# Second feed-forward: nine product buffers, later weighing and down products, and a pause of GpSimd during routing

## The diff under test

The ring of the second feed-forward grows from five to nine buffers; the four added ones lie in the tile `pair`, which attention used, so the product of chunk 5 also waits for attention's last transposition. Weighing moves from one chunk behind to two, the down products from three behind to four. Before it weighs chunks 5, 14 and 23, GpSimd waits until the routing weights of the next batch are made (`routed`, set at the end of r4). The front of the top-1 mixture for the first three batches starts one chunk later; for the first two, the rest of it and the dispatch move by one chunk as well.

```diff
--- before.py
+++ after.py
@@ -240,6 +240,7 @@
         L0_LATER = [(-4, "S"), (-3, "A"), (1, "T"), (3, "R"), (3, "r0"), (4, "r1"), (4, "r2"), (5, "r3"), (5, "r4"),
                     (7, "W")]
         QUIET = {3: 2, NK + 1: 3, 2 * NK + 4: 4}
+        QUIET_1 = {NK * b + 5: B + b + 2 for b in range(B - 1)}
         L1_LATER = [(2, "T"), (4, "R"), (5, "r0"), (5, "r1"), (6, "r2"), (6, "r3"), (7, "r4"),
                     (8, "W")]
         L1_FRONT = [(0, "S"), (2, "A"), (3, "T"), (4, "R1"), (5, "m1"), (6, "C"), (7, "m2"), (7, "m3")]
@@ -275,14 +276,15 @@
 
         def weighs_at(s, i):
             if s:
-                return [i - 1] if 1 <= i <= NF else []
+                return [i - 2] if 2 <= i < NF else [NF - 1 - n for n in reversed(range(2))] if i == NF else []
             first = {0: [0], 9: [1], 10: [2, 3], 11: [4, 5], 12: [6, 7], 13: [8, 9], 15: [10, 11], 16: [12, 13], 17: [14, 15],
                      18: [16, 17], 20: [18], NF: [NF - 2, NF - 1]}
             return first.get(i, [i - 2] if 21 <= i < NF else [])
 
         def downs_at(s, i):
             if s:
-                return [i - 3] if 3 <= i < NF + 1 else [NF - 2, NF - 1] if i == NF + 1 else []
+                last = range(NF - 4, NF)
+                return [i - 4] if 4 <= i < NF else {NF: last[:-2], NF + 1: last[-2:]}.get(i, [])
             first = {2: [0], 10: [1, 2], 11: [3, 4], 12: [5, 6], 13: [7], 14: [8], 16: [9, 10], 17: [11, 12], 18: [13, 14],
                      19: [15, 16], 20: [17], NF: [NF - 4, NF - 3], NF + 1: [NF - 2, NF - 1]}
             return first.get(i, [i - 4] if 22 <= i < NF else [])
@@ -295,11 +297,12 @@
             put(key, i + (1 if key == "f1" else 3), "A", ST_F1, b)
         for b in range(B - 1):
             later = b < B - 2
-            front("f1", NK * b + 12, ST_M0, b, [(0, "S"), (1, "A"), (3, "T"), (4 + later, "R1"), (5 + later, "m1"), (6 + later, "C"),
-                                                (6 + later, "m2")])
-            side.setdefault(("f1", NK * b + 19 + later), []).insert(0, ("m3", ST_M0, b))
+            late = 1 if later else 0
+            front("f1", NK * b + 12, ST_M0, b, [(1, "S"), (1 + 1, "A"), (3 + late, "T"), (4 + later + late, "R1"), (5 + later + late, "m1"),
+                                                (6 + later + late, "C"), (6 + later + late, "m2")])
+            side.setdefault(("f1", NK * b + 19 + later + late), []).insert(0, ("m3", ST_M0, b))
             for j in range(TB):
-                put(*(("f1", NK * b + 22 + j) if b < B - 2 else ("m0", 1)), "D", ST_M0, TB * b + j)
+                put(*(("f1", NK * b + 23 + j) if b < B - 2 else ("m0", 1)), "D", ST_M0, TB * b + j)
         front("m0", 0, ST_M0, B - 1, L1_FRONT)
         for j in range(TB):
             put("m0", 7, "D", ST_M0, NT - TB + j)
@@ -392,7 +395,7 @@
             return NC * (B * s + i // NK) + i % NK - 1
 
         def slot_of(s, i):
-            return ring0[i % 9] if s == 0 else (ring0[0:3] + ring0[7:9])[i % 5]
+            return ring0[i % 9] if s == 0 else (ring0[0:3] + ring0[7:9] + ring0[3:7])[i % 9]
 
         def spread(n, read):
             if n == B:
@@ -544,8 +547,9 @@
                 if i % NK == 0:
                     return
                 m = weighed(s, i)
-                if s == 0 and i in QUIET:
-                    pool.wait_ge(routed, QUIET[i])
+                quiet = QUIET_1 if s else QUIET
+                if i in quiet:
+                    pool.wait_ge(routed, quiet[i])
                 pool.wait_ge(mul_done, NF * s + i + 1)
                 pool.wait_ge(cw_in[m % CW_BUFS], 16 * (m // CW_BUFS + 1))
                 a = slot_of(s, i)
@@ -903,12 +907,12 @@
             def mul(s, i):
                 n = NF * s + i
                 v.wait_ge(silu_done, n + 1)
-                if s and i < 5:
+                if s and i < 9:
                     v.wait_ge(dn_done, NF)
-                elif s:
-                    v.wait_ge(dn_done, n - 4)
                 elif n >= 9:
                     v.wait_ge(dn_done, n - 8)
+                if s and i == 5:
+                    v.wait_ge(misc, at["FT", ST_AT, B - 1] + 1)
                 v.tensor_tensor(slot_of(s, i), sil[:, n % 2, :], GU[n % 2][:, 1, :], ALU.mult).then_inc(mul_done, 1)
 
             def add_y(s, b):
```

## The program it belongs to

```python
x = x + 0.5 * _L0_ffn_ref(_layernorm(x, axis=-1), ...)
x = x + _L0_attn_ref(_layernorm(x, axis=-1), ...)
x = x + 0.5 * _L0_ffn_ref(_layernorm(x, axis=-1), ...)   # the second feed-forward
x = x + 0.5 * _L1_ffn_ref(_layernorm(x, axis=-1), ...)
...
def _L0_ffn_ref(...):
    scores = _sigmoid(xf @ gate_w.T)
    sfc = scores + gate_bias
    # 2 of 4 groups by the sum of their two best, then 4 of 16 experts
    topk_w = 2.5 * topk_w / (topk_w.sum(-1, keepdims=True) + 1e-20)
    hg = jnp.einsum('nh,eih->nei', xf, Wg)
    hu = jnp.einsum('nh,eih->nei', xf, Wu)
    act = jax.nn.silu(hg) * hu
    y = jnp.einsum('nei,ne,ehi->nh', act, cw, Wd)
    shared = jax.nn.silu(xf @ Ws_g.T) * (xf @ Ws_u.T) @ Ws_d.T
    return x + y + shared
```

## The kernel as it stood

| | before |
|---|---|
| time, median of 3 runs | 579.4 us (578.9 to 581.76) |
| profiled execution, its own time | 581.73 us |
| its span in the profile | 579.7 us |
| TensorE busy over the span | 519.0 us (90%) |
| VectorE busy | 412.6 us (71%) |
| ScalarE busy | 265.5 us (46%) |
| GpSimd busy | 217.1 us (37%) |
| mean granted TensorE clock | 0.962 |

### Its profile

One profiled execution on the slowest core, in us unless ns is written; L12 is line 12 of the kernel. 1 busy time (PEld: TensorE's weight loads), 2 busy tenths in 40 slices (PEclk: granted clock), 3 DMA queues, 4 the chain that ended last, 5 costly groups with the idle time before them and its releaser, 6 DMA issues.

```text
span 579.7 us, 9680 instructions
## 1 busy us (share of the span) xinstructions
PE 519.0 (90%) x3308; PEld 378.6 (65%) x3308; DVE 412.6 (71%) x1224; ACT 265.5 (46%) x461; POOL 217.1 (37%) x235
## 2 busy tenths in 40 slices
PE   6989988998999999999899989897989998999793
PEld 3767876875555555655548878786747954554693
DVE  4988677358796797798756796968548737973681
ACT  4983242324665664676674334362213308820230
POOL 1244815421232232123244443636552641156064
PEclk9999998998999999999999999999999998979797
DMA  6143583615316216223425313232013130121210
GB/s 211 31 147 110 164 208 112 194 56 169 110 57 192 83 57 184 65 83 86 136 92 237 110 57 113 69 117 64 29 35 85 40 94 1 37 66 36 75 39 25
DMA packets 42208, 56.17 MB, mean 97 GB/s; under 512 B 5842, under 2 KB 22768, under 8 KB 41904
## 3 DMA queue, kind: packets, MB, share of 16 engines
q1 hardware_dynamic: 40112, 51.73, 29.4%
q0 software_dynamic: 2048, 3.83, 2.0%
HBM read 40.77 MB, written 15.07 MB: 96 GB/s over the span
## 4 chain that ended last, share of the span: by engine, by line
PE 56%; DVE 20%; issue 9%; ACT 7%; POOL 4%; DMA 3%; POOLq 0%; SPq 0%; DVEq 0%
PE ps L1190 6%; PE ps L1338 6%; PE ps L1307 6%; PE ps L1192 6%; PE ps L1191 6%; PE ps L1323 5%; PE ps L1424 5%; PE ps L1265 5%; PE ps L1461 4%; DVE xn L821 3%; DVE tile_max L925 2%; PE ps L1310 2%; POOL disp L568 1%; ACT sil L646 1%; POOL xs L540 1%
## 5 line engine op out<-in xcount | busy, mean ns | idle before, releaser
L925 DVE TENSOR_REDUCE tile_max<-ps 128x4 f32<-128x512 f32 x160 | 101.8, 682 | 22.8 <-PE ps L1307 14.2
L646 ACT ACTIVATE sil<-ps 128x512 f32<-128x512 f32 x72 | 43.0, 598 | 90.6 <-PE ps L1192 90.3
L663 ACT ACTIVATE arena_f<-ps 128x512 f32<-128x512 f32 x112 | 61.5, 601 | 26.4 <-PE ps L1323 26.0
L1461 PE MATMUL ps<-maskb,identb 128*128 128x512 bf16 x268 | 68.4, 411 | 5.2 <-ACT mgb L624 5.2
L1190 PE MATMUL ps<-xh,wuh 128*128 128x512 f32 x144 | 64.1, 445 | 9.6 <-DVE xd L912 6.8
L1323 PE MATMUL ps<-arena_r,krow 128*128 128x512 f32 x160 | 69.5, 447 | 1.3 <-issue 1.2
L1307 PE MATMUL ps<-arena_r,qrow 128*128 128x512 f32 x160 | 67.3, 432 | 3.1 <-DVE tile_max L925 2.9
L540 POOL TENSOR_TENSOR xs<-veps,mhalf 128x4 f32<-128x4 f32 x24 | 25.8, 1076 | 98.9 <-DVE veps L814 98.7
L1192 PE MATMUL ps<-xl,wuh 128*128 128x512 f32 x144 | 58.6, 407 | 0.0
L1191 PE MATMUL ps<-xh,wul 128*128 128x512 f32 x144 | 58.3, 405 | 0.0
L560 POOL TENSOR_SCALAR_AFFINE_SELECT arena_f<-arena_f 128x512 f32<-128x512 f32 x32 | 20.4, 638 | 88.4 <-ACT arena_f L663 88.4
(11 more groups left out here) (202 smaller groups left out, 1178.5 us busy)
## 6 DMA issues: line engine op xcount, KB each, us to landing
xf<-cw_rows SPq DMA_DIRECT2D x44, 256.0 KB, 3.7
cwb_own<-cw_rows SPq DMA_DIRECT2D x20, 256.0 KB, 3.8
arena_f<-in_w SPq DMA_DIRECT2D x2, 2048.0 KB, 10.0
qrow<-q_rows SPq DMA_DIRECT2D x16, 192.0 KB
arena_r<-k_rows SPq DMA_DIRECT2D x64, 48.0 KB
krow<-k_rows SPq DMA_DIRECT2D x16, 192.0 KB
arena_r<-q_rows SPq DMA_DIRECT2D x64, 48.0 KB
disp<-empty SPq DMA_DIRECT2D x2, 1056.0 KB, 9.1
```

The source lines that it names most:

```text
L646: sc.activation(sil[:, n % 2, :], GU[n % 2][:, 0, :], ACT.Silu).then_inc(silu_done, 1)
L663: sc.activation(pt[k][:, :, P * (t - k):P * (t - k) + P], src, ACT.Exp, scale=DH ** -0.5).then_inc(exp_done, 1)
L925: v.tensor_reduce(tile_max[g % 2][:, t, k, :], src, X, ALU.max).then_inc(max_done, 1)
L1461: pe.matmul(SL[0], identb[:, :], maskb[:, :].unsqueeze(1).broadcast_to([P, 4, P]), start=True, stop=True)
```

## A guess before measuring

TensorE sets the pace, waiting for VectorE. Of 5.8 us of VectorE freed, 2 us were taken off; of the remaining 4, mostly where TensorE waits, with a little clock, 3 us off the end: 576.2 us, range 572 to 580.

## Timing with the edit

Slower: a run takes 0.66% more time than it did.

The kernel became slower: the ratio of the time after to the time before is 1.0066, with a 95% interval of 1.0047 to 1.0085.

What follows compares the result with a forecast made beforehand.

Steps and rivals of the forecast that it cites:

- What bounds the stage: Second feed-forward: TensorE sets the pace, about 2.3 us a chunk, waiting 7.1 us for VectorE's product; more buffers remove almost nothing.
- What the pause frees, and where: VectorE beside GpSimd's weighing: 5.8 us freed at routing's end, mask product and normalisations (about 3 us), mostly where TensorE waits.
- The price of the later front and of the owed weighings: Two weighings owed when routing begins, normalisation and routing in one chunk: 2 us taken off the gain.
- The clock: TensorE's granted clock, falling to 0.66 after bursts of waits at another microsecond or two each, would be regained a little.
- The other side: Crowded chunk and GpSimd's backlog make TensorE wait another microsecond per batch, next transposition later: about 583 us; slower, chance 0.11.

## Review

### Why the prediction was wrong

The main cause of the slower time is that the front of the top-1 mixture (its statistics, normalisation and transposition) starts one chunk later, and it costs most at the third batch, whose transposition stays where it was, in chunk 33 of the second feed-forward's 36 chunks (0 to 35). TensorE waits there 4.68 us for VectorE's normalisation, against 1.61 us before. From the silu of chunk 31 to the last one are 20.0 us, against 15.8 us before: 4.2 of the 6.0 us that the change loses between attention's last transposition and the last silu. With this later front alone the kernel before took 1.0047 times its time (1.0009 to 1.0085), the wait there was 3.98 us and the same part 19.0 us; with the pause alone, and the old front, it was 15.8 us. The whole change took 1.0066 times the time of before. Over all three batches the transposition waits 12.8 us between 300 and 418 us, against 1.6 us before, while TensorE's wait before the up product fell only from 7.1 to 0.6 us.

In front of chunk 31 a gain and a loss meet. From the first silu to that of chunk 31 are 95.9 us, against 94.1 us before. With GpSimd weighing before its side work, and nothing else changed, they are 90.9 us. So weighings that come late in a burst cost 4.9 us there, more than the 3.2 us by which that kernel is ahead of before. It took 1.0023 times the time of before (0.9994 to 1.0052), an interval that still overlaps that of the whole change (1.0047 to 1.0085). The parts in microseconds come from one profile of each kernel.

One run warns against taking the later front for the only cost. With the front put back, the down products three behind and the weighing still two behind, the kernel took 1.0087 times the time of before (1.0051 to 1.0123). Its down products waited 6.2 us for weighings, with one chunk between the two instead of two; the whole change has no such wait between 300 and 418 us. So it is not the change without its later front. A kernel with the third batch's front alone put back was not run.

**What bounds the stage: right.** The prediction held that TensorE sets the pace and waits for VectorE's product, not for a buffer or a weighing, so that nine buffers bring almost nothing. In the profiles no product waits for a buffer, before or after. That the buffers alone are free of cost was not separated; a run with the old lags and nine buffers stayed undecided in its time (ratio 1.0047, but 5.6 us more from attention's last transposition to the experts' first).

**What the pause frees, and where: the step that failed.** The prediction took 5.8 us of VectorE's time as freed, about 3 us of it at the normalisations, because their later start would put them into a pause. The line at the end of the routing did fall from 2.3 to 0.5 us, the one long mask product from 1.18 to 0.23 us, and the sixteen normalisations from 12.1 to 8.2 us. But without the pause, and all else as in the change, the normalisations took 8.2 us as well; with the pause alone they took 12.1 us. So the later start freed them, and the pause freed only the routing. The prediction then held that most of the freed time lies where TensorE waits. With the pause alone the time was 0.9984 of before (0.9946 to 1.0021), and three of TensorE's waits for VectorE's product, 5.5 us in all, were as long as before. TensorE waits for the product right behind the head of the routing; what the pause frees comes after that product, where the chain had slack.

**The price of the later front and of the owed weighings: mis-sized.** The prediction took off 2 us for both, and gave the third batch no price of its own, though its normalisation came one chunk closer to its transposition; with the later front alone, that batch cost 3.2 us (19.0 instead of 15.8 us). At two of the stage's three routings, operations at the head that never lasted over 0.23 us in the second feed-forward of before lasted 0.97 to 2.21 us, and the chunk of the second routing took VectorE 7.8 us instead of 4.68 us. Two of GpSimd's three weighings there were late for one reason: its list has the power of the chunk (the inverse root that the normalisation needs) ahead of the weighing, the power waits for VectorE's statistics, and with a lag of two chunks the products to be weighed stand finished behind it. GpSimd waited 19.2 us before the power, 15.0 us before the change.

**The clock: wrong in sign.** The prediction hoped for a little clock regained. The time at the lower level (1.2 GHz) in the stage rose from 6.8 to 16.9 us, behind waits of 3.2, 4.9 and 4.7 us, where before had waits of at most 2.6 us. With filler products of TensorE put into these three waits it fell to 3.4 us, the last silu came 4.2 us sooner, and 2.9 us were left at the experts' first transposition. The Trainium skill, page "TensorE: Matmul & The Clock Gate", section "HAM oscillation — how this bites in real kernels", counts half of the throttled time as loss in a kernel whose waits let the clock fall again and again; for the 13.5 us that the fillers took away that would be an estimate of 6.8 us. Both measured figures are lower.

**The other side was named in part.** The prediction's strongest way to a slower time, the crowded chunk, GpSimd's backlog and a later transposition, happened at the first two batches; it was given a chance of 0.11, and the third batch was not in it. The absolute time was missed by more than the ratio tells, since the median of before over all eighteen runs was 581.92 us and not the 579.4 us that the forecast started from.

Some of VectorE's operations last longer while GpSimd weighs: the pairwise minimum at the head of the routing (two inputs in SBUF) lasted 180 and 186 ns, and 1322 ns where a weighing ran beside it. The product of silu and up half, with one input in PSUM, lasted 667 to 689 ns in its sixteen runs in the new buffers, weighing or no weighing. Both agree with the Trainium skill, page "SBUF — State Buffer", section "Who interferes with whom": an operation of VectorE with two inputs in SBUF contends with one of GpSimd that reads SBUF, and one with a single such input outside its two-port modes does not.

### What to carry to other kernels

Before time that an engine frees is counted as a gain, find the instruction that the bounding engine waits for, and count only what lies ahead of it: here the end of the routing was freed behind it, and with the pause alone that brought nothing (0.9984 of before, 0.9946 to 1.0021). When a step is moved later, move what waits for it too, or count the slack between them: here the third batch's normalisation moved and its transposition did not, and TensorE waited 4.68 us instead of 1.61 us. When a lag is made longer, look at what else stands in the same engine's list: work that was ready runs behind an in-order wait, comes late in a burst, and meets another engine's critical part. And a wait of TensorE costs more than its length where the clock falls with it: fillers in three waits brought the last silu 4.2 us sooner.

### What was not expected of the hardware

A small operation of VectorE was held through two operations of GpSimd in a row. In the profile after, L874, of 16 elements a partition, lasted 2.21 us from 365.49 us: it began during a dispatch of GpSimd (an indirect DMA, 365.13 to 366.33 us) and ended with the weighing behind it (366.35 to 367.66 us). With GpSimd weighing before its side work the same operation lasted 2.22 us from 367.81 us, across a dispatch from 367.46 us and the weighing behind it, which ended at 369.99 us. GpSimd's spans are rough, so which part of the dispatch held it is open. VectorE's row and GpSimd's rows of the timeline:

```profile
365.49 2.21 DVE L874 TENSOR_TENSOR gt<-gt 128x16 f32<-128x16 f32 x1
```

```profile
365.13 1.20 POOL L572 DMA_INDIRECT disp<-xs,idx_s  x1 [0.18 <-issue]
366.35 1.31 POOL L556 TENSOR_TENSOR xd<-xd,xf 128x512 f32<-128x512 f32 x1
```
